# One square in sixteen moved from GpSimd to ScalarE in Attention B

**Profile.** One profiled execution on the slowest core, in us unless ns is written; L12 is line 12 of the kernel. 1 busy time (PEld: TensorE's weight loads), 2 busy tenths in 40 slices (PEclk: granted clock), 3 DMA queues, 4 the chain that ended last, 5 costly groups with the idle time before them and its releaser, 6 DMA issues. The chain is left out here.

```text
span 3105.8 us, 29959 instructions; the slowest of 8 cores (3075.8 to 3105.8 us)
## 1 busy us (share of the span) xinstructions
PE 2269.7 (73%) x10980; PEld 863.4 (28%) x10980; DVE 2532.6 (82%) x3249; ACT 2343.2 (75%) x2086; POOL 895.5 (29%) x274
## 2 busy tenths in 40 slices
PE   5699999889663686766866768667676676766856
PEld 3133333354340222222222222222222222222213
DVE  3778778255566999999999999999999999999943
ACT  1166666600024999999999999999999999999991
POOL 0100000000010072542724526336254372443600
PEclk8799999977775798988988889889898898888987
DMA  2100000000021000000000000000000000000001
GB/s 64 28 12 17 17 12 14 29 6 1 16 61 41 11 0 11 11 0 11 1 11 11 1 11 0 11 10 1 10 8 4 10 1 11 10 1 1 1 0 40
DMA packets 28242, 39.77 MB, mean 13 GB/s; under 512 B 5824, under 2 KB 23104, under 8 KB 28096
## 3 DMA queue, kind: packets, MB, share of 16 engines
q1 hardware_dynamic: 28096, 37.86, 4.4%
HBM read 27.68 MB, written 9.96 MB: 12 GB/s over the span
## 5 line engine op out<-in xcount | busy, mean ns | idle before, releaser
L1421 POOL TENSOR_TENSOR ab_f<-ab_f 128x3072 f32<-128x3072 f32 (+1 forms) x150 | 845.9, 5648 | 1155.7 <-DVE ab_neg L1345 1155.7
L1274 PE MATMUL ab_psX<-ab_f,ab_per_right 128*128 128x512 f32 x768 | 430.5, 643 | 325.8 <-ACT ab_f L1450 325.7
L1339 DVE TENSOR_SCALAR ab_f<-ab_psC 128x1024 f32<-128x1024 f32 (+1 forms) x614 | 597.9, 1035 | 49.3 <-PE ab_psC L1245 26.6
L1355 DVE TENSOR_TENSOR ab_f<-ab_psC,ab_f 128x1024 f32<-128x1024 f32 (+1 forms) x615 | 590.7, 1036 | 5.0 <-PE ab_psC L1249 3.3
L1245 PE MATMUL ab_psC<-ab_qs,ab_ks 97*128 97x512 bf16 (+1 forms) x1024 | 390.6, 419 | 167.4 <-DVE ab_f L1339 93.7
L1436 ACT ACTIVATE ab_f<-ab_f 128x4096 f32<-128x4096 f32 x128 | 454.8, 3608 | 53.0 <-POOL ab_f L1421 52.6
L1459 ACT ACTIVATE ab_f<-ab_f 128x2048 f32<-128x2048 f32 x256 | 492.0, 1922 | 1.0
L1245 PE MATMUL ab_psC<-X 97*128 97x512 bf16 (+1 forms) x1024 | 382.0, 408 | 119.6 <-DVE ab_f L1339 85.8
L1468 ACT ACTIVATE ab_f<-ab_f 128x4096 f32<-128x4096 f32 x128 | 450.7, 3603 | 1.0 <-DVE ab_f L1355 0.9
L430 DVE TENSOR_REDUCE aa_pmax<-aa_ps 128x1 f32<-128x512 f32 (+3 forms) x640 | 357.3, 606 | 92.2 <-PE aa_ps L550 56.4
L533 ACT ACTIVATE aa_pt<-aa_ps 128x512 f32<-128x512 f32 (+3 forms) x640 | 305.8, 548 | 147.2 <-PE aa_ps L550 142.6
(11 more groups left out here) (187 smaller groups left out, 2093.2 us busy)
## 6 DMA issues: line engine op xcount, KB each, us to landing
f_ew<-in_expert_w SPq DMA_DIRECT2D x4, 1024.0 KB
aa_q<-parts_a_q SPq DMA_DIRECT2D x32, 96.0 KB
aa_k<-parts_a_k SPq DMA_DIRECT2D x32, 96.0 KB
parts_b_q<-pb_part SPq DMA_DIRECT2D x24, 128.0 KB
parts_b_k<-pb_part SPq DMA_DIRECT2D x24, 128.0 KB
X<-in_x SPq DMA_DIRECT2D x4, 512.0 KB, 8.8
parts_a_q<-pa_part SPq DMA_DIRECT2D x24, 64.0 KB, 1.9
parts_a_k<-pa_part SPq DMA_DIRECT2D x24, 64.0 KB, 1.9
```

The costliest lines, as they stand in the source:

```text
L1274: nc.tensor.matmul(psX[k % 2][:], per_right[:], f[:, i, c:c + BANK], start=True, stop=False)
L1339: last = nc.vector.tensor_scalar(place_of(n)[:, a:b, :], cosine, CLIP, -CLIP, ALU.min, ALU.max)
L1355: last = nc.vector.tensor_tensor(place_of(n)[:, a:b, :], numerator, place_of(n)[:, a:b, :], ALU.mult)
L1421: nc.gpsimd.tensor_tensor(cols, cols, cols, ALU.mult).then_inc(squared, 1)
```

**Starting point.**

- time, median of 3 (lowest to highest): 3108.01 us (3103.37 to 3128.01)
- the profiled execution's own time; its span: 3107.56 us; 3105.8 us
- spans of the eight cores: 3075.8 to 3105.8 us
- busy: VectorE, ScalarE, TensorE, GpSimd: 2532.6, 2343.2, 2269.7, 895.5 us
- attention B, 2000 to 2128 us: the same, of 128 us: 120.63, 122.21, 90.12, 57.60 us
- GpSimd squares (L1421): count, busy, idle before: 150, 845.9 us, 1155.7 us
- ScalarE roots (L1436): count, busy, idle before: 128, 454.8 us, 53.0 us

**Task.**

```python
cos = jnp.einsum('bhsd,bhtd->bhst', q, k)
g_dist = jnp.arccos(jnp.clip(cos, -1.0 + EPS, 1.0 - EPS)) * SPHERE_RADIUS
attn_score = (1.0 + g_dist / BANDWIDTH ** 0.5) ** (-D_INTRINSIC - ALPHA)
n_r = jnp.sum(attn_score, axis=-1)
n_c = jnp.sum(attn_score, axis=-2)
k_tilde = (n_r ** (-A))[..., :, None] * attn_score * (n_c ** (-A))[..., None, :]
probs = k_tilde / jnp.maximum(jnp.sum(k_tilde, axis=-1, keepdims=True), 1e-12)
out = jnp.einsum('bhst,bhtd->bhsd', probs, v)
```

**Modification.** ScalarE squares the last tile of heads 1 to 15 itself, ahead of their last root. GpSimd squares the other fifteen tiles: its tenth piece has one tile in place of two. The sixteenth tile's square waits for the last sign marks, and the last root waits for both the square and GpSimd's pieces. Head 0 is as it was.

```diff
-            squares = early + [(c, c + pair_cols) for c in range(PAIRS * beside_clips, NT * T, pair_cols)]
-            squares_of = [next(k + 1 for k, (_, c1) in enumerate(squares) if c1 >= (p + 1) * pair_cols) for p in range(PAIRS)]
+            by_pool = (NT - 1) * T
+            squares = early + [(c, min(c + pair_cols, by_pool)) for c in range(PAIRS * beside_clips, by_pool, pair_cols)]
+            squares_of = [next(k + 1 for k, (_, c1) in enumerate(squares) if c1 >= min((p + 1) * pair_cols, by_pool)) for p in range(PAIRS)]
...
                         def root_pair(head, p):
                             pair = flat(2 * p, 2 * p + 1)
+                            rest = pair if head == 0 else f[:, NT - 1, :] if p == PAIRS - 1 else None
+                            if rest is not None:
+
+                                act.wait_ge(neg_ready, head * NT + 2 * p + 2)
+                                nc.scalar.activation(rest, rest, ACT.Square).then_inc(self_squared, 1)
+
+                                act.wait_ge(self_squared, p + 1 if head == 0 else PAIRS + head)
                             if head > 0:
 
                                 act.wait_ge(squared, (head - 1) * len(squares) + squares_of[p])
-                            else:
-
-                                act.wait_ge(neg_ready, 2 * p + 2)
-                                nc.scalar.activation(pair, pair, ACT.Square).then_inc(first_squared, 1)
-
-                                act.wait_ge(first_squared, p + 1)
                             nc.scalar.activation(pair, pair, ACT.Abs_reciprocal_sqrt, bias=1.0, scale=-1.0).then_inc(rooted, 1)
```

More of the change, by code:

```diff
@@ L1181, in attention_b_stage @@
                 neg_ready = sem("neg_ready")
-                squared, first_squared = sem("squared"), sem("first_squared")
+                squared, self_squared = sem("squared"), sem("self_squared")
                 rooted, arctaned = sem("rooted"), sem("arctaned")
```

**Outcome.** The kernel now needs 0.57% less time.

| | before | after |
|---|---|---|
| median, 22 runs each | 3109.62 us | 3092.55 us |
| ratio after / before, 95% interval | | 0.9943 (0.9922 to 0.9964) |
| profiled execution's own time; span | 3107.56; 3105.8 us | 3095.75; 3093.9 us |
| GpSimd busy, ScalarE busy, VectorE busy | 895.5, 2343.2, 2532.6 us | 844.3, 2371.6, 2533.2 us |

The kernel is faster by 17 us at the medians; the ratio's interval is 11 to 24 us. This and every other ratio here leaves out runs that took longer while part of the chip ran at a lower clock, so medians and ratios need not agree exactly.

What follows compares the result with a forecast made beforehand. Attention B was taken to set most of the time, with ScalarE carrying its chain. Per head, 3.35 us of wait less 1.93 and about 0.1 us gives 1.3 us; times fifteen, 20 us, so 3088 us, range 3079 to 3103 us.

Steps and rivals of the forecast that it cites:

- That the wait would go entirely: Attention B, later heads: halving GpSimd's last square ends it 3.5 us earlier, removing ScalarE's 3.35 us wait before the eighth root.
- The square's price: ScalarE, later heads: squaring one tile costs 1.93 us plus about 0.1 us waiting on its own square; net gain 1.3 us.
- The total: Fifteen later heads of attention B: 1.3 us gained per head, 20 us in all.
- No further table load: ScalarE's roots: their table is loaded 16 times, once per head, and the added squares need no more loads.
- That VectorE would follow, with a thin margin: VectorE after its half angles: its 2.06 us wait for ScalarE exceeds the 1.3 us gain, so it should move up too.
- That TensorE might take some back: Attention B's bank-wise logarithms: TensorE's feeding of them may take back some of the gain; no size given.
- The other side: GpSimd's squares end no earlier, the wait stays, fifteen ScalarE squares add 29 us: 3137 us; slower by over 1%, chance 0.04.

**Why the prediction was right, and where its sum was off.**

**The main cause.** Before, ScalarE waited 3.35 us in every later head ahead of its eighth root for GpSimd's last piece, in a stage that ScalarE paces. The change ends GpSimd's pieces 3.41 us earlier (their closing block takes 15.84 us, not 19.25) and puts a square of 1.90 us in the place of the wait. The eighth root then starts 5.45 us after the seventh in place of 6.98 us. With GpSimd's tile taken away alone, and no square on ScalarE (the tile was left unsquared), the stage got shorter by 3.40 us a head, the whole wait; with an unused square of one tile put alone into the wait of the kernel before, the ratio was 1.0001 (0.9991 to 1.0012). The change is the difference of the two: GpSimd's half brings 3.40 us, and ScalarE's square, which is free only while there is a wait to lie in, gives 1.9 of them back.

**That the wait would go entirely: right.** GpSimd was forecast to end 3.5 us earlier, just before the seventh root; it ended 3.41 us earlier, 0.09 us before that root, as its square of one tile takes 3.60 us and not quite half of the 7.01 us for two. The idle time ahead of the roots fell from 52.6 to 2.3 us.

**The square's price: the term that was mis-sized.** The prediction charged 1.93 us for it, taken from another activation of the same size, and added 0.1 us for its wait on itself, which made the gain 1.3 us a head. Measured: the square took 1.90 us, began 0.10 us before the seventh root's record ends (2049.37 against 2049.47 us), and the eighth root followed 0.03 us behind it. So the square took 1.83 us out of the wait and not 2.03 us: 0.03 us less for itself, 0.07 us less for the wait, and 0.10 us of overlap that the sum did not have. The gain was 1.53 us a head, 21.3 us over the fourteen heads between the first and last table load. The Trainium skill, "ScalarE: Activation LUTs", section "What ACT_TABLE_LOAD costs", gives 186 ns + 0.833 ns per element for an activation with constant scale and bias, and an overlap of about 93 ns from one to the next; by that formula a tile of 2048 is an estimated 1892 ns. The trace agrees, with 1894 ns and an overlap of 0.10 us.

**The total.** 20 us were forecast. The whole kernel showed 17 us at the medians, 11 to 24 us by the interval of the ratio; the stage alone showed 21.3 us in fourteen heads, which at 1.53 us for the fifteenth is about 23 us. The interval holds both. The profile has the whole of it on a core where attention B began at the same time in both kernels (950.5 and 949.7 us): its span fell by 23.8 us, so nothing has to be found that takes the difference back. That the 17 us at the medians lie so near the 20 us forecast is in part luck, as the forecast was too small by 3 us in the stage.

**No further table load: right.** There were 16 before and 16 after.

**That VectorE would follow, with a thin margin: right that it follows, too careful on the margin.** Its wait behind the half angles fell from 2.06 to 0.55 us. But when the stage was made 3.40 us a head shorter, by leaving the square out, VectorE followed that as well, with no wait left there: its next wait, for TensorE, had been 2.34 us and shrank to 1.09 and 0.23 us, and it still waited 1.14 us for ScalarE behind that. Here the wait at one place was only part of the engine's slack.

**That TensorE might take some back: it did not.** ScalarE's idle time ahead of its bank-wise logarithms, from 1000 to 2960 us, was 39.7 us before and after.

**The other side.** The slower outcome, 29 us, was to come if GpSimd's squares ended no earlier, so that the wait stayed and ScalarE's squares were added to it. GpSimd's squares did end earlier. The price was wrong too: with GpSimd's squares as they were and an unused square on ScalarE, the square lay inside the wait and cost nothing (ratio 1.0001). How much GpSimd works was no cause in itself: with an unused square keeping it busy for 900.5 us (895.5 before, 844.3 after), the kernel had the changed kernel's stage (1911.5 us between the loads) and a ratio of 0.9953 (0.9934 to 0.9972). The Trainium skill, "GPSIMD Engine Reference", section "Specifications", has GpSimd and VectorE share their access to SBUF, with contention for VectorE's instructions in a two-port mode or with two inputs from SBUF. VectorE's products read one input from PSUM, and the trace agrees: 33 of them took 32.09 us with GpSimd's extra square beside them and 32.09 us without it. GpSimd does hold up another instruction of VectorE, the sign marks, by some 0.4 to 0.5 us where one of its earlier squares still runs (the rows are in the last section); the change left those squares alone, and from 1800 to 2700 us the marks took 2592 ns on average both before and after.

**What the size means.** Two tiles are too much: GpSimd ends 3.6 us before the seventh root does, ScalarE pays 3.60 us, and the ratio was 1.0020 (0.9998 to 1.0042), the whole gain lost. One tile is already past the balance, as GpSimd's pieces end at 2049.38 us and the eighth root starts only at 2051.30 us, behind ScalarE's own square. A smaller piece may do better. One tile less saves GpSimd 3.41 us (7.01 less 3.60) and one tile more costs ScalarE 1.71 us (3.60 less 1.89), so by an estimate from these rows both would end together with about 0.6 of a tile moved, and the gain would be about 2.1 us a head. No run tried it.

**What to carry to other kernels.**

When the engine that paces a stage waits for a helper, part of the helper's work can be moved onto the pacing engine itself: once the wait is gone, the gain is the wait less the moved work, and beyond that point each further piece costs its full time (a second tile lost the whole gain here). Work that still lies inside a wait costs nothing (an unused square did so here). So look for the piece with which the helper ends just when the pacing engine is done with its own share. Measure such a change over the stage (here between the first and last table load), since spans of whole executions carried 10 us that belonged to earlier stages.

**What the runs showed of the hardware that was not expected.**

An activation that reads and writes another tile than the one before it begins 0.10 us before the record of the earlier one ends (2049.37 against 2049.47 us in the changed kernel), and a root that waits by semaphore for a square just ahead of it on the same engine starts only 0.03 us after the square's end (2051.30 against 2051.27 us). I had counted 0.1 us for that wait.

VectorE's sign marks take longer when a square of GpSimd still runs as they start. In the kernel before:

```profile
1996.04 5.31 POOL L1421 TENSOR_TENSOR ab_f<-ab_f 128x3072 f32<-128x3072 f32 x1 [2.23 <-DVE ab_neg L1345]
...
2000.83 2.66 DVE L1345 TENSOR_SCALAR ab_neg<-ab_f 128x4096 uint8<-128x4096 f32 x1
...
2018.64 5.31 POOL L1421 TENSOR_TENSOR ab_f<-ab_f 128x3072 f32<-128x3072 f32 x1 [2.23 <-DVE ab_neg L1345]
...
2024.29 2.29 DVE L1345 TENSOR_SCALAR ab_neg<-ab_f 128x4096 uint8<-128x4096 f32 x1
...
2026.66 5.31 POOL L1421 TENSOR_TENSOR ab_f<-ab_f 128x3072 f32<-128x3072 f32 x1 [2.71 <-DVE ab_neg L1345]
...
2031.28 2.83 DVE L1345 TENSOR_SCALAR ab_neg<-ab_f 128x4096 uint8<-128x4096 f32 x1
```

The mark at 2024.29 us starts after the square's end and takes 2.29 us. The one at 2000.83 us starts 0.52 us before the end of a square and takes 2.66 us, the one at 2031.28 us 0.69 us before it and takes 2.83 us. Both end 2.14 us behind the square, as if they got under way only when it was over.
